# Keys for two batches at once, two buffers of widened values, and a power in four parts, in a two-layer decoder kernel

### Which function is being tuned?

```python
# layer 0, cross attention: 16 heads of 64, 77 context tokens
q = x @ Wq
k, v = jnp.split(context @ Wkv, 2, axis=-1)
sim = jnp.einsum('bhid,bhjd->bhij', q, k) * SCALE
sim = jnp.clip(jnp.where(mask[:, None, None, :], sim, max_neg), -5.0, 5.0)
out = jnp.einsum('bhij,bhjd->bhid', jax.nn.softmax(sim, axis=-1), v)
x = _layernorm(x + out @ Wo + bo)
# layer 1, last block: causal attention on rms_norm(x), then feed-forward
x = x + attention(rms_norm(x), wq, wk, wv, wo, q_gain, k_gain)
h = rms_norm(x)
h = jnp.square(jax.nn.relu(bank_linear(h, ...)))   # 128 -> 512
x = _layernorm(x + bank_linear(h, ...))            # 512 -> 128
```

### What does the change do?

In the layer-0 cross stage the transposed context is kept for two pairs of batches; in every batch TensorE makes four of the eight chunks of keys, but for both batches of a pair (154 columns), and the kept keys have two buffers as well. The second write of a normalised row (x itself) moves behind the second normalise. In the feed-forward the widened values have two buffers, so the relu waits for the narrow product of two turns ago, and the loops of TensorE, ScalarE and VectorE are unrolled. In the causal stage the power of the 28 remaining batches is split: 4 ahead of the loop, 12 in each of its first two bodies.

```diff
--- before.py
+++ after.py
@@ -757,8 +757,8 @@
     with ExitStack() as stack:
         sp_ = Space(nc, stack, "x0")
         sb, ps = sp_.sb, sp_.ps
-        xs, xT, xb, cT = sb("xs", [P, P]), sb("xT", [P, P]), sb("xb", [P, P]), sb("cT", [P, S2])
-        qT, kT, v = sb("qT", [P, CHUNKS, P]), sb("kT", [P, CHUNKS, S2]), sb("v", [S2, H * DH])
+        xs, xT, xb, cT = sb("xs", [P, P]), sb("xT", [P, P]), sb("xb", [P, P]), sb("cT", [P, 2, 2 * S2])
+        qT, kT, v = sb("qT", [P, CHUNKS, P]), sb("kT", [P, 2, CHUNKS, 2 * S2]), sb("v", [S2, H * DH])
         ceiling = sb("ceiling", [S2, NB])
         probs = sb("probs", [S2, 2, 2, GROUP, P])
         den, rden = sb("den", [P, GROUPS, P]), sb("rden", [P, GROUPS, P])
@@ -821,9 +821,9 @@
                 pool.wait_ge(s.xT_ps, b)
                 pool.tensor_copy(xs[:], G.x[:, b, :]).then_inc(s.xs_ready, 1)
 
-            def take_ctx(b):
-                pool.wait_ge(s.v_ps, b)
-                pool.tensor_copy(cT[:], G.ctxT[:, b, :]).then_inc(s.cT_ready, 1)
+            def take_ctx(b, pair):
+                pool.wait_ge(s.v_ps, b - 2)
+                pool.tensor_copy(cT[:, pair].rearrange("p (k t) -> p k t", k=2), G.ctxT[:, bass.ds(b, 2), :]).then_inc(s.cT_ready, 2)
 
             def residual(b):
                 pool.tensor_tensor(xb[:], G.x[:, b, :], G.x0_bo[:], ALU.add).then_inc(s.xb_ready, 1)
@@ -838,7 +838,8 @@
                 own.end()
 
             take_x(0)
-            take_ctx(0)
+            for pair in range(2):
+                pool.tensor_copy(cT[:, pair].rearrange("p (k t) -> p k t", k=2), G.ctxT[:, 2 * pair:2 * pair + 2, :]).then_inc(s.cT_ready, 2)
             residual(0)
             take_x(1)
 
@@ -862,8 +863,8 @@
                                         bounds_check=E * TILES * P - 1, oob_is_err=False).then_inc(scattered[j], 16)
 
             def body(b, at, turn):
-                if at < NB - 1:
-                    take_ctx(b + 1)
+                if at % 2 and at < NB - 4:
+                    take_ctx(b + 3, (at + 3) // 2 % 2)
                 if at < NB - 2:
                     take_x(b + 2)
                 if at == 8:
@@ -903,31 +904,34 @@
                                    G.x0_wq[:, c * P:(c + 1) * P], xT[:], start=True, stop=True)
                 mm.then_inc(s.q_ps, 1)
 
-            def keys(b):
-                pe.wait_ge(s.cT_ready, b + 1)
-                pe.wait_ge(exped[1], b)
-                for c in range(CHUNKS):
-                    mm = pe.matmul(score_ps[1][:, c // GROUP, (c % GROUP) * S2:(c % GROUP + 1) * S2],
-                                   G.x0_wkv[:, c * P:(c + 1) * P], cT[:], start=True, stop=True)
+            def keys(b, at):
+
+                pe.wait_ge(s.cT_ready, b + 2 - at % 2)
+                if at >= 2:
+                    pe.wait_ge(exped[1], b - 1)
+                for n in range(GROUP):
+                    c = GROUP * (at % 2) + n
+                    mm = pe.matmul(score_ps[1][:, n // 2, n % 2 * 2 * S2:(n % 2 + 1) * 2 * S2],
+                                   G.x0_wkv[:, c * P:(c + 1) * P], cT[:, at // 2 % 2, :], start=True, stop=True)
                 mm.then_inc(s.k_ps, 1)
 
-            def values(b):
+            def values(b, at):
                 for k in range(2):
                     pe.wait_ge(normed[k], b)
-                    mm = pe.matmul(wide_ps[0:S2, k, :], cT[:], G.x0_wkv[:, H * DH + k * 512:H * DH + (k + 1) * 512],
+                    mm = pe.matmul(wide_ps[0:S2, k, :], cT[:, at // 2 % 2, at % 2 * S2:(at % 2 + 1) * S2], G.x0_wkv[:, H * DH + k * 512:H * DH + (k + 1) * 512],
                                    start=True, stop=True)
                 mm.then_inc(s.v_ps, 1)
 
-            def score(b, u):
+            def score(b, at, u):
                 if u == 0:
                     pe.wait_ge(s.q_ready, b + 1)
-                    pe.wait_ge(s.k_ready, b + 1)
+                    pe.wait_ge(s.k_ready, b + (1 if at == NB - 1 else 2))
                 for m in range(GROUP):
                     c = GROUP * u + m
                     for a in range(2):
                         half = slice(a * DH, (a + 1) * DH)
-                        mm = pe.matmul(score_ps[u][0:S2, a, m * P:(m + 1) * P], kT[half, c, :], qT[half, c, :], start=True, stop=True,
-                                       skip_group_check=True)
+                        mm = pe.matmul(score_ps[u][0:S2, a, m * P:(m + 1) * P], kT[half, at // 2 % 2, c, at % 2 * S2:(at % 2 + 1) * S2],
+                                       qT[half, c, :], start=True, stop=True, skip_group_check=True)
                 mm.then_inc(scored[u], 1)
 
             def sum_and_mix(b, u):
@@ -960,12 +964,14 @@
 
             turn_x(0)
             queries(0)
-            keys(0)
+            keys(0, 0)
             pe.wait_ge(s.xT_ready, 1)
             turn_x(1)
-            score(0, 0)
-            score(0, 1)
-            values(0)
+            pe.wait_ge(s.k_ready, 1)
+            keys(1, 1)
+            score(0, 0, 0)
+            score(0, 0, 1)
+            values(0, 0)
 
             def turn_routed(b):
                 pe.wait_ge(s.xr_ready, b + 1)
@@ -985,8 +991,8 @@
                 if left:
                     queries(b + 1)
                 sum_and_mix(b, 0)
-                if left:
-                    keys(b + 1)
+                if left == 2:
+                    keys(b + 2, at + 2)
                 sum_and_mix(b, 1)
                 if at >= 1:
                     pe.wait_ge(s.r_ready, b)
@@ -999,9 +1005,9 @@
                 if left == 2:
                     turn_x(b + 2)
                 if left:
-                    score(b + 1, 0)
-                    score(b + 1, 1)
-                    values(b + 1)
+                    score(b + 1, at + 1, 0)
+                    score(b + 1, at + 1, 1)
+                    values(b + 1, at + 1)
                 if left == 2:
                     pe.wait_ge(s.xT_ready, b + 3)
                 if at >= 1:
@@ -1031,9 +1037,10 @@
                 act.wait_ge(s.q_ps, b + 1)
                 act.copy(qT[:].rearrange("p (k c) t -> p k (c t)", k=2), score_ps[0][:]).then_inc(s.q_ready, 1)
 
-            def k_out(b):
+            def k_out(b, at):
                 act.wait_ge(s.k_ps, b + 1)
-                act.copy(kT[:].rearrange("p (k c) t -> p k (c t)", k=2), score_ps[1][:, :, 0:GROUP * S2]).then_inc(s.k_ready, 1)
+                act.copy(kT[:, at // 2 % 2, GROUP * (at % 2):GROUP * (at % 2 + 1), :].rearrange("p (k c) t -> p k (c t)", k=2),
+                         score_ps[1][:, :, 0:GROUP * S2]).then_inc(s.k_ready, 1)
 
             def v_out(b):
                 act.wait_ge(s.v_ps, b + 1)
@@ -1052,8 +1059,9 @@
             act.activation(two[:], two[:], ACT.Exp).then_inc(s.two_out, 1)
             xT_out(0)
             q_out(0)
-            k_out(0)
+            k_out(0, 0)
             xT_out(1)
+            k_out(1, 1)
             exps(0, 0)
             exps(0, 1)
             v_out(0)
@@ -1072,8 +1080,8 @@
                 if left:
                     q_out(b + 1)
                 sums_out(b, 0)
-                if left:
-                    k_out(b + 1)
+                if left == 2:
+                    k_out(b + 2, at + 2)
                 sums_out(b, 1)
                 if left == 2:
                     xT_out(b + 2)
@@ -1112,6 +1120,7 @@
 
             def residual(b):
                 own = Own(dve, s.own_res, 1, b, G.spare[:])
+                dve.wait_ge(s.x_out, b)
                 dve.wait_ge(s.y_ps, b + 1)
                 dve.wait_ge(s.xb_ready, b + 1)
                 dve.tensor_tensor(r[:], y_ps, xb[:], ALU.add).then_inc(s.r_ready, 1)
@@ -1120,10 +1129,12 @@
                 dve.bn_aggr(mv[:], stats[:]).then_inc(s.stats_ready, 1)
                 own.end()
 
-            def norm_x(b):
+            def norm_routed(b):
                 dve.wait_ge(s.rstd_ready, b + 1)
                 dve.wait_ge(s.rT_ps, b)
                 dve.tensor_scalar(xr[:], r[:], mv[:, 0:1], rstd[:], ALU.subtract, ALU.mult).then_inc(s.xr_ready, 1)
+
+            def norm_x(b):
                 dve.tensor_scalar(G.x[:, b, :], r[:], mv[:, 0:1], rstd[:], ALU.subtract, ALU.mult).then_inc(s.x_out, 1)
 
             own = Own(dve, s.own_bank, 8, 0)
@@ -1198,9 +1209,11 @@
                 reciprocals(b, 0)
                 normalise(b, 0)
                 if at >= 1:
-                    norm_x(b - 1)
+                    norm_routed(b - 1)
                 reciprocals(b, 1)
                 normalise(b, 1)
+                if at >= 1:
+                    norm_x(b - 1)
                 if at < NB - 1:
                     clip(b + 1, 0)
                     clip(b + 1, 1)
@@ -1212,6 +1225,7 @@
             over_quads(dve, NB, body)
             residual(NB - 1)
             logit_out(NB - 2, NB - 2)
+            norm_routed(NB - 1)
             norm_x(NB - 1)
             logit_out(NB - 1, NB - 1)
             choose_expert(NB // 4 - 1)
@@ -1889,7 +1903,7 @@
             if causal:
```

(27 more changed lines are left out.)

### What does the profiler show before the change?

One profiled execution on the slowest core, in us unless ns is written; L12 is line 12 of the kernel. 1 busy time (PEld: TensorE's weight loads), 2 busy tenths in 40 slices (PEclk: granted clock), 3 DMA queues, 4 the chain that ended last, 5 costly groups with the idle time before them and its releaser, 6 DMA issues. The chain is left out here.

```text
span 2203.7 us, 72560 instructions
## 1 busy us (share of the span) xinstructions
PE 1979.2 (90%) x29880; PEld 1465.4 (66%) x29880; DVE 1379.0 (63%) x4046; ACT 872.5 (40%) x1566; POOL 624.0 (28%) x1232
## 2 busy tenths in 40 slices
PE   6999999978999999678999999997888857999977
PEld 4666666657888888567677777775777744554545
DVE  4777777764566666522677777774555535666636
ACT  2444444433444444212434444342444523444422
POOL 2333333322122222300431111111222226555422
PEclk9999999998999999889999999998999978999998
DMA  6000000002000000021000000000000000000000
GB/s 260 0 0 0 0 0 0 0 1 92 1 7 7 5 5 6 10 62 41 25 10 0 0 0 0 0 0 1 1 0 0 0 1 1 0 0 0 0 5 33
DMA packets 21017, 31.72 MB, mean 14 GB/s; under 512 B 3115, under 2 KB 15060, under 8 KB 20424
## 3 DMA queue, kind: packets, MB, share of 16 engines
q1 hardware_dynamic: 18312, 24.22, 3.1%
q0 software_dynamic: 2624, 6.36, 0.9%
HBM read 21.33 MB, written 9.44 MB: 14 GB/s over the span
## 5 line engine op out<-in xcount | busy, mean ns | idle before, releaser
L1104 DVE RECIPROCAL x_rden<-x_den 128x256 f32<-128x256 f32 x64 | 112.2, 1753 | 62.9 <-ACT x_den L1049 60.6
L2179 DVE TENSOR_REDUCE f_q_pad<-f_rows_ps 128x16 f32<-128x2048 f32 x32 | 73.4, 2293 | 77.8 <-PE f_rows_ps L1961 77.8
L1420 POOL TENSOR_TENSOR t_rstd<-t_mv,g_consts 128x1 f32<-128x1 f32 x32 | 33.5, 1048 | 298.1 <-DVE t_mv L1681 298.1
L1880 POOL TENSOR_TENSOR f_gain<-f_gain,g_consts 128x20 f32<-128x20 f32 x32 | 114.1, 3566 | 2.5
L1666 DVE RECIPROCAL t_rden<-t_den 128x256 f32<-128x256 f32 x64 | 111.0, 1735 | 3.6 <-ACT t_den L1622 3.6
L2085 ACT ACTIVATE f_probs<-f_cols_ps 128x1024 f32<-128x1024 f32 x64 | 62.0, 1021 | 82.3 <-PE f_cols_ps L1979 82.3
L2085 ACT ACTIVATE x_probs<-x_cols_ps 77x1024 f32<-77x1024 f32 x64 | 61.8, 1015 | 53.5 <-PE x_cols_ps L1984 53.5
L1615 ACT ACTIVATE t_w_a<-t_score_ps 128x1024 f32<-128x1024 f32 x64 | 65.6, 1024 | 40.7 <-PE t_score_ps L1521 37.2
L1659 DVE SCALAR_TENSOR_TENSOR t_w_a<-t_w_a,g_consts 128x1024 f32<-128x1024 f32 x64 | 77.1, 1205 | 2.3 <-ACT t_w_b L1616 2.3
L537 ACT ACTIVATE a_probs<-a_wide_ps 128x1024 f32<-128x1024 f32 x64 | 62.0, 1021 | 28.8 <-PE a_wide_ps L395 28.8
L826 POOL COPY x_cT<-g_ctxT 128x77 f32<-128x77 f32 (+1 forms) x32 | 8.0, 249 | 230.5 <-PE x_wide_ps L917 230.5
(11 more groups left out here) (428 smaller groups left out, 5536.8 us busy)
## 6 DMA issues: line engine op xcount, KB each, us to landing
g_m_w<-in_m_w SPq DMA_DIRECT2D x2, 2048.0 KB, 18.3
expert_slots<-x_zero SPq DMA_DIRECT2D x8, 320.0 KB, 3.3
m_tok<-expert_slots SPq DMA_DIRECT2D x8, 320.0 KB, 3.5
expert_results<-m_res SPq DMA_DIRECT2D x8, 320.0 KB, 2.8
g_x<-in_x SPq DMA_DIRECT2D x4, 512.0 KB, 5.3
out<-g_x SPq DMA_DIRECT2D x8, 256.0 KB, 2.0
g_ctxT<-in_ctxT SPq DMA_DIRECT2D x1, 1232.0 KB, 8.6
g_x_wkv<-in_x_wkv SPq DMA_DIRECT2D x1, 1024.0 KB
```

The costliest lines, as they stand in the source:

```text
L1104: dve.reciprocal(rden[:, PAIR * u:PAIR * (u + 1), :], den[:, PAIR * u:PAIR * (u + 1), :]).then_inc(inverted[u], 1)
L1880: own(pool.tensor_tensor(gain[:], gain[:], G.c_mhalf[:].broadcast_to([P, QK]), ALU.pow))
L2179: dve.tensor_reduce(q_pad[:, par, :, :, HD].rearrange("p c l -> p l c"), rows_ps[:, :, 0:GROUPS * KEYS].rearrange("p l (c k) -> p l c k", ...
```

### What were the times without the change?

| what | us |
|---|---|
| time, median of 3 runs (2215.9 to 2224.09) | 2222.28 |
| the profiled execution: its own time / its span | 2205.45 / 2203.7 |
| TensorE busy in the span | 1979.2 (90%) |
| VectorE / ScalarE / GpSimd busy | 1379.0 / 872.5 / 624.0 |
| layer-0 cross stage, 510 to 922: TensorE busy, of 412.0 | 406.68, granted clock 0.99 |
| the same stretch: VectorE / ScalarE / GpSimd busy | 274.10 / 179.59 / 85.95 |
| start of the causal stage, 1800 to 1840: TensorE busy, of 40.0 | 16.60, granted clock 0.50 |
| causal stage, 1840 to 2113: TensorE / GpSimd busy, of 273.0 | 252.21 / 130.52 |
| feed-forward, 2113 to 2204: TensorE busy, of 91.0 | 66.97, granted clock 0.88 |
| power over 4 batches at the start of the causal stage | 1.05 |
| feed-forward chain: end of a narrow product 2143.06, next widening 2143.79 | 0.73 between, six times |

### What happened to the run time?

Faster: a run takes 1.4% less time than it did.

| | before | after |
|---|---|---|
| median, us | 2222.27 (2215.9 to 2224.09, 4 runs) | 2187.72 (2183.04 to 2188.43, 4 runs) |
| ratio | 1 | 0.9856, 95% interval 0.9826 to 0.9885 |
| profiled execution: time / span, us | 2205.45 / 2203.7 | 2188.25 / 2186.5 |
| TensorE busy in the span, us | 1979.2 | 1966.1 |

The medians are 34.5 us apart, the profiled spans only 17.2. The ratio is the recorded estimate and not the quotient of the medians; it stands for 32.0 us of 2222.27. Where the spans differ can be read from the first and last start of one product in each stage.

The account below looks back on a forecast made before the run. TensorE was taken to bound all three places; keys 18.6, causal power 3.5 and feed-forward 9 us sum to 31 us, with 2 us held back: 2193 us, 8 in 10 between 2180 and 2208.

Parts of the forecast that it names:

- Keys: Layer-0 cross stage: half as many key records take 1.17 us a batch instead of 2.01; net 18.6 us in 30 batches.
- the 146: Layer-0 cross keys: a record of 154 columns should cost about 146 ns, against 127 ns for one of 77.
- the new wait for the routed rows: Layer-0 cross stage: routed rows have 0.66 us of slack, so some 0.2 us of the 0.84 saved becomes waiting.
- Causal power: Entry to the causal loop: power over 4 columns, 1.05 us instead of 4.81, saves 3.8 us; 3.5 us kept.
- the two later parts of the power: Causal loop: these parts, near 2.8 us each, fall where GpSimd is half busy.
- Feed-forward: Last stage: two buffers of widened values and a shorter gap at the end save 9 of 10.5 us.
- three gains: Feed-forward: 0.73 us standing goes six times (4.4 us); end gap 3.86 to near 0.8; 3.1 us more if clock holds.
- The 2 us held back for unrolled code and new waits: Whole kernel: a reserve of 2 us set against the 31 us sum, giving 2193 us.
- The strongest way to slower: Layer-0 cross: clock 0.90 instead of 0.99 costs about 40 us, ending at 2232 us; slower given 0.03.
- The sum: Whole kernel: 18.6 + 3.5 + 9 = 31 us saved, before the 2 us held back.

Follow-up runs that it names:

- the three parts alone: The cross, feed-forward and causal parts of the change, each run as the only change to the kernel before: ratios 0.9928, 0.9942 and 0.9995.

### Why was the prediction right, and where its terms were off?

**The main cause.** The changed kernel is faster chiefly because TensorE, which bounds the layer-0 cross stage, makes the keys of two batches with one load of the weights and so half as many products. With the cross part alone the kernel took 0.9928 of the time before (15.9 us less; 14.4 between the medians), and the stretch from the first to the last query product fell from 395.5 to 380.2 us. With the write of x put back in its old place it was 380.4 us, so that write has no share that can be seen. The second buffers of context and keys had no wait to remove: TensorE was busy all of the 388.0 us of the loop before, and 368.7 us of 371.8 after. The second cause is the second buffer of widened values in the feed-forward, 10.8 to 11.8 us in the traces; the split power added nothing that can be seen.

**Keys, forecast 18.6 us, measured 14.9 to 15.3.** The prediction said that a product of 77 columns is not priced by its columns, so that half as many products of 154 would hold TensorE for less. That was right: in one batch sixteen records of 77 columns took 2.01 us, and the sixteen of the queries, with 128 columns, 1.95. So each record has a cost that its columns do not set. That this cost is the load of the weights is read from their 1.86 us beside the 2.01; no run separates it from another cost of a record. The Trainium skill, on the page "TensorE: Matmul & The Clock Gate", section "LDWEIGHTS (loading the stationary operand)", puts the nanoseconds of a load at its columns divided by 1.2; an estimate from that is about 107 ns for 128 columns. The trace agrees nearly, with 16 loads of the keys in 1.86 us, 116 ns each.

The size was off in three places. Eight records of 154 columns took 1.31 us, 164 ns each, and not the 146 that were scaled down from records of 512 columns; what the scaling left out is not shown. So 0.70 us a batch came off instead of 0.84, and likewise by the start of the next products (1.24 us instead of 1.94). Next, the first batch now makes the keys in two steps before its scores can begin: from its queries to its scores it took 8.77 us instead of 7.20, 1.6 us that the sum did not have. The third error went the other way: the new wait for the routed rows was forecast at 0.2 us a batch; TensorE's idle time grew by 3.1 us over the loop, 0.1 a batch. 30 times 0.70, less 3.1 and 1.6, is 16.3 us, 1.0 to 1.4 us more than was measured. The forecast's own sum has a slip as well: 0.84 less 0.2 is 0.64 and not 0.62, which makes 19.2 us in 30 batches.

**Causal power, forecast 3.5 us, measured 4.0 gained and 4.2 to 5.1 given back.** The prediction let the power over 4 batches shorten TensorE's wait ahead of the loop, and took the two later parts of the power to cost next to nothing. This step failed. The entry did shrink from 27.9 to 23.9 us. But the prediction said that the later parts fall where GpSimd is half busy, and read that from the share of a whole stage. GpSimd's idle time in a body, 3.9 us, lies ahead of the head gains, where it waits for VectorE; the power over 12 batches stood behind them, where its next work, the scaled rows, was due. TensorE waited 2.39 us in the third body, and from 1.2 us behind the wait its granted clock was 1.2 GHz instead of 2.4 for most of 3.6 us (2.09 us instead of 1.14 for the same eight products, 1.65 instead of 1.03 for the four ahead of them). In the first body, behind the shorter entry, the clock came back one group of products later, 1.89 us instead of 1.04. Together these are 4.8 of the 5.1 us. With the power in four parts as the only change the kernel took 0.9995 of the time before, with a loop of 272.4 us instead of 268.2. The traces without the split power have loops of 268.1 to 269.6 us, so against the longest of them 2.8 to 3.7 us were given back: most of the gain, if not all. With the same powers placed ahead of the gains, the wait was gone and the loop took 268.5 us, at the same entry of 23.9; that kernel's whole time cannot show a gain so small, its ratio being 1.0003 with 0.9974 to 1.0031.

**Feed-forward, forecast 9 of 10.5 us, measured 10.8 to 11.8.** The prediction had three gains: TensorE's standing of 0.73 us between two turns, the gap ahead of the last narrow product, and the clock behind that gap. Right in kind, and somewhat too small. A turn lost 1.02 us rather than the 0.73 of the gap, as products that follow each other also overlap at their ends (a narrow product ends at 2144.27, the next widening starts at 2144.10): 6.1 us in six turns. The gap at the end fell from 3.86 to 0.83 us, and the last narrow product from 6.69 to 3.84, since the clock held (granted clock 1.00 in that product, 0.55 before): 3.03 and 2.85. Together 12.0. The 2 us held back for unrolled code and new waits were not needed as a charge on this stage: unrolled with one buffer it took 85.9 us, against 85.5 before, and with the second buffer too it took 74.7. The second buffer is the cause; it was not run without the unrolled loops.

**The strongest way to slower** that the prediction named was a lower granted clock in the cross stage from denser work. It did not come: the loop there kept a granted clock of 1.00.

**The sum.** 31 us were forecast from these terms, and 2193 us after a reserve; 2187.72 were measured. The agreement is partly luck. In the traces the touched stretches give 25.6 us. The ratio's interval is 25.6 to 38.7 us, and the three parts alone multiply to 0.9865, 29.8 us, while the differences of their medians (14.4, 6.2 and 0.6) add up to 21.2. The medians are 34.5 us apart as the four runs of before had a median of 2222.27 us, where 40 later ones had one of 2212; against those, 2187.72 is 24 us less. The keys gave 3 to 4 us less than was forecast, the power 2 to 5 less, the feed-forward 2 to 3 more, and the long runs of the kernel before made up for the difference.

### What carries over to other kernels?

Where a product with fewer columns takes no less time (here 77 columns against 128), put two batches' columns behind one load; price it by the hold time of the engine, and add what the first batch now waits for. Move work into an engine's idle time only after reading on which side of its next due result that time lies: a share of busy time doesn't tell. Count a gain at a stage's entry only when the bodies behind it have been followed until they stand where they stood.

### What did the runs show of the hardware?

The granted clock falls at different places in executions of the same code. In the layer-1 cross stage, which no kernel here changes, the stretch took 280.7 us in the kernel before, 282.5 in a second trace of it, and 289.6 in the kernel with only the second buffer and the unrolled loops of the feed-forward. The windows view of the first and the last of these gives the stretch, its length, the busy time of TensorE's products, its weight loads, VectorE, ScalarE and GpSimd, then the granted clock (third figure from the end) and two figures of the DMA:

```profile
1647.00:1707.00 60.00, 53.02 (x948) 44.41 (x949) 30.74 (x87) 30.78 (x53) 16.15 (x47) 1.00 0.00 0
```

```profile
1524.00:1586.00 62.00, 49.85 (x758) 42.82 (x758) 25.25 (x69) 23.53 (x44) 14.06 (x41) 0.83 0.01 1
1586.00:1648.00 62.00, 54.62 (x952) 45.47 (x951) 32.41 (x94) 30.87 (x56) 15.30 (x46) 1.00 0.00 0
1648.00:1710.00 62.00, 56.45 (x857) 48.64 (x849) 28.43 (x82) 26.96 (x47) 14.30 (x42) 0.83 0.00 0
```

TensorE was busy 54.62 of 62 us in the window ahead of the last fall, much as in the others. In steps of 5 us the clock there was 1.00 until 1665, 0.77 in the next step, and 0.50 to 0.52 from 1670 to 1685, though TensorE had been busy 4.3 to 4.7 us of each step from 1650 to 1670 and none of its recorded waits between 1640 and 1715 was longer than 0.6 us. A window at 0.83 holds about a tenth fewer products than the one at 1.00 (857 against 952). The mean clock of the runs of the kernel before went from 0.962 at 2205 us to 0.952 at 2225. That this sets their time is not shown. The Trainium skill, on the page "TensorE: Matmul & The Clock Gate", section "What's actually happening", says that the monitor that sets the clock does not start anew with the kernel, so that the moment of a change varies from run to run; the runs here agree with such a spread, but don't show the monitor itself. A difference of spans between two single traces, below 20 us, is therefore read by stretches or not at all.
